# Adder layers on one core: a map over all four images, a ring of seven single tiles, one box sum of the summed channels

## The edit

A map now spans all four images (128 x 4096), with the images 33 rows apart so that a merged map's operations run over one long range of rows. PE's four column groups serve the four images instead of four groups of output channels, so all 64 output channels of an image accumulate in 8 banks during one loop of three turns. The ring holds seven single maps, each freed by its own 8 matmul calls (the trace records two instructions for one call). 23 output channels instead of 16 have two taps folded. Some maps are taken out of the loop: four open the banks (`early`), twenty close them (`late`), a quarter at a time. The channels are summed by PE first, so DVE makes one box sum for all images. The weight sum is a bias of ACT's copy out of PSUM, made in the phase ahead of the layers. The return to the natural layout comes ahead of the statistics in both layers, and scale and bias are applied after it. The top-k phase gives its semaphores back, with a barrier.

```diff
+SLOTS = 7
 
...
+MERGED = 23
+COST_DVE, COST_CHAIN, COST_ACT = 2.2, 4.6, 3.56
+TILE = 4 * 33 * W
+CPROWS = 4 * 33 + 2
+AHEAD = [(16 * q, 2) for q in range(NJ)]
+BEHIND = [(16 * q + 8, 2) for q in range(NJ)]
+
+
+def merged(o):
+
+    return o * MERGED // CH != (o + 1) * MERGED // CH
+
+
+def shared(tiles, dve=0.0, act=0.0):
+
...
+    for o, taps in tiles:
+        if len(taps) > 1 or dve + COST_DVE <= act + COST_ACT:
+            dve += COST_DVE + COST_CHAIN * (len(taps) - 1)
+            out.append((o, taps, "dve"))
+        else:
+            act += COST_ACT
+            out.append((o, taps, "act"))
     return out
+
+
+def adder_tiles():
+
+    tiles = []
+    for o in range(CH):
+        for taps in ([(0, 1), (2,)] if merged(o) else [(0,), (1,), (2,)]):
+            if (o, taps[0]) not in AHEAD + BEHIND:
+                tiles.append((o, taps))
+    return shared(tiles)
+
+
+def late_tiles():
+
+    tiles = [(q, o, tx, ty) for q in range(NJ) for o, tx in (AHEAD[q], BEHIND[q]) for ty in range(3)
+             if ty or (o, tx) not in AHEAD]
+    plan = shared([(o, (tx,)) for _, o, tx, _ in tiles], dve=2 * COST_DVE)
+    return [[(o, tx, ty, plan[n][2]) for n, (r, o, tx, ty) in enumerate(tiles) if r == q] for q in range(NJ)]
 
...
-        phase(top_k)
+        phase(top_k, recycle=True)
...
+            spread, one = sb("spread", [CH, 2, NJ, 8, NI]), sb("one", [CH, 1])
+            w_spread, w_ps, w_taken = sem("w_spread"), sem("w_ps"), sem("w_taken")
             with nc.Block() as blk:
...
+                    for i in range(2):
+                        for q in range(NJ):
+                            c = 256 + NJ * i + q
+                            mm = t.matmul(PS[:, 7, c:c + 1], spread[:, i, q].rearrange("p r i -> p (r i)"), one[:, :],
+                                          start=True, stop=True)
+                    mm.then_inc(w_ps, 1)
...
+                    a.activation(WBIAS[:, :], PS[:, 7, 256:256 + 2 * NJ], ACT.Copy).then_inc(w_taken, 1)
                     gn.act(a, 4, n=1)
...
+                        v.tensor_copy(spread[:, i], total[0:CH, i, :].rearrange("p (q i) -> p q i", i=NI)
+                                      .unsqueeze(2).broadcast_to([CH, NJ, 8, NI]))
+                    v.drain().then_inc(w_spread, 1)
...
+                CP = sb("CP", [128, CPROWS, WP])
+                Z = sb("Z", [128, SLOTS - 1, TILE])
+                last = P2[:, :, :, :].rearrange("p b y x -> p (b y x)")
+                SO = XP[:, :, :, :].rearrange("p b y x -> p (b y x)")
+                padded_sum = SO[:, 0:HP * WP].rearrange("p (y x) -> p y x", x=WP)
+                rowsum = SO[:, HP * WP:HP * WP + HP * W].rearrange("p (y x) -> p y x", x=W)
+                BOX = sb("BOX", [128, PX])
+                box4 = BOX[:, :].rearrange("p (y x) -> p y x", x=W)
                 st6 = sb("st6", [128, NBANK, 6])
...
+                tiles, late = adder_tiles(), late_tiles()
+                flat_late = [t for quarter in late for t in quarter]
+                early = [(o, tx, 0, "act" if q == 1 else "dve") for q, (o, tx) in enumerate(AHEAD)]
+                PER_SLOT = len(tiles) // SLOTS
+                assert len(tiles) % SLOTS == 0
+                first_slot = SLOTS - len(early)
...
+                def tile(slot):
+                    return last[:, 0:TILE] if slot == SLOTS - 1 else Z[:, slot, :]
+
+                def by_image(slot):
+                    return tile(slot).rearrange("p (b f) -> p b f", b=NB)[:, :, 0:PX]\
+                        .rearrange("p b (y x) -> p b y x", x=W)
+
+                def by_row(slot):
+                    return tile(slot)[:, 0:TILE - W].rearrange("p (r x) -> p r x", x=W)
+
+                def seen(ty, tx):
+                    return CP[:, ds(ty, 33 * NB), tx:tx + W].rearrange("p (b y) x -> p b y x", b=NB)[:, :, 0:H]
+
+                def seen_rows(ty, tx):
+                    return CP[:, ds(ty, 33 * NB - 1), tx:tx + W]
+
+                def weight(ty, tx, o):
+                    return ds(ty * 3 * CH + (tx * CH + o), 1)
+
+                def pixels(k):
+                    y = 33 * (k // 2) + 1 + 16 * (k % 2)
+                    return CP[:, y:y + 16, 1:W + 1]
...
+                        t.wait_ge(c_sb, NBANK)
+                        for half in range(2):
+                            for b in range(NB):
+                                mm = t.matmul(PS[32 * b:32 * b + 32, 6 + half, :], K["adder_x"][:, :],
+                                              pixels(2 * b + half), start=True, stop=True, skip_group_check=True)
+                        mm.then_inc(sum_ps, 1)
+
+                        def add_map(slot, o, start=False):
+                            q, i = o // NI, o % NI
+                            for half in range(2):
+                                for b in range(NB):
+                                    c = TILE // NB * b + BANK * half
+                                    mm = t.matmul(PS[32 * b:32 * b + 32, 2 * q + half, :],
+                                                  K["adder_out"][:, 32 * i:32 * i + 32], tile(slot)[:, c:c + BANK],
+                                                  start=start, stop=False, skip_group_check=True)
+                            mm.then_inc(z_free[slot], 1)
+
+                        for n, (o, tx, ty, e) in enumerate(early):
+                            t.wait_ge(z_dve if e == "dve" else z_act, made_early[e][n])
+                            if o // NI == 3:
+                                t.wait_ge(sum_sb, 1)
+                            add_map(first_slot + n, o, start=True)
+                        with t.Fori(0, 3, 1) as ty:
+                            for r, (o, taps, e) in enumerate(tiles):
+                                t.wait_ge(z_dve if e == "dve" else z_act, made(ty, r, e))
+                                add_map(r % SLOTS, o)
+                        n = 0
+                        for q, quarter in enumerate(late):
+                            for o, tx, ty, e in quarter:
+                                t.wait_ge(z_dve if e == "dve" else z_act, last_made(n, e))
+                                add_map(n % SLOTS, o)
+                                n += 1
+                            t.wait_ge(box, 1)
+                            for half in range(2):
+                                t.matmul(PS[:, 2 * q + half, :], K["ident"][:, :],
+                                         BOX[:, BANK * half:BANK * half + BANK], start=False, stop=True,
+                                         skip_group_check=True).then_inc(s_ps, 1)
+
+                        def to_natural(half, images):
+                            for q in range(NJ):
+                                for b in images:
+                                    mm = t.matmul(PS[:, 2 * b + half, :],
+                                                  K["to_nat"][32 * b:32 * b + 32, 128 * q:128 * q + 128],
+                                                  SO[32 * b:32 * b + 32, BANK * (2 * q + half):BANK * (2 * q + half + 1)],
+                                                  start=(q == 0), stop=(q == NJ - 1), skip_group_check=True)
+                            mm.then_inc(nat_ps, 1)
...
+                        t.wait_ge(s_sb, NBANK)
+                        to_natural(0, (1, 2, 3))
+                        to_natural(1, (0, 1, 2, 3))
+                        gn.pe(t, NJ, K["mean_alike"][:, :])
+                        t.wait_ge(normed, 1)
...
+                        mm.then_inc(nat_ps, 1)
+                        t.wait_ge(scaled, 1)
+                        to_natural(0, (0,))
...
+                        def make(slot, ty, tx, o):
+                            a.activation(by_image(slot), seen(ty, tx), ACT.Relu,
+                                         bias=ANf[:, weight(ty, tx, o)]).then_inc(z_act, 1)
+
+                        for n, (o, tx, ty, e) in enumerate(early):
+                            if e == "act":
+                                a.wait_ge(z_free[first_slot + n], 1)
+                                make(first_slot + n, ty, tx, o)
+                        a.wait_ge(sum_ps, 1)
+                        a.wait_ge(ready, 2)
+                        a.activation(padded_sum[:, 1:H + 1, 1:W + 1],
+                                     PS[:, 6:8, :].rearrange("p a (y x) -> p (a y) x", x=W),
+                                     ACT.Copy).then_inc(sum_sb, 1)
+                        with a.Fori(0, 3, 1) as ty:
+                            for r, (o, taps, e) in enumerate(tiles):
+                                if e == "act":
+                                    a.wait_ge(z_free[r % SLOTS], free(ty, r))
+                                    make(r % SLOTS, ty, taps[0], o)
+                        for n, (o, tx, ty, e) in enumerate(flat_late):
+                            if e == "act":
+                                a.wait_ge(z_free[n % SLOTS], last_free(n))
+                                make(n % SLOTS, ty, tx, o)
```

(210 more changed lines are left out.)

96 lines of the change are left out of this document (19 added, 77 removed).

## What the kernel has to compute

```python
def _adder3x3(x, w):
    N, C, H, W = x.shape
    xp = jnp.pad(x, ((0, 0), (0, 0), (1, 1), (1, 1)))
    patches = jnp.stack([xp[:, :, i:i + H, j:j + W] for i in range(3) for j in range(3)], axis=2)
    patches = patches.reshape(N, C * 9, H, W).transpose(0, 2, 3, 1)
    wf = w.reshape(w.shape[0], -1)

    def per_co(wc):
        return -jnp.sum(jnp.abs(patches - wc), axis=-1)
    out = jax.lax.map(per_co, wf)
    return jnp.transpose(out, (1, 0, 2, 3))

out = _adder3x3(_conv3x3(x, conv1_w, stride=1), add1_w)
out = jax.nn.relu(_bn_train(out, bn1_g, bn1_b))     # mean and variance over images and pixels
out = _adder3x3(_conv3x3(out, conv2_w, stride=1), add2_w)
out = _bn_train(out, bn2_g, bn2_b)
return jax.nn.relu(out + x)
```

## Where the time went without the edit

| what | value |
|---|---|
| time, median of 3 (lowest to highest) | 3834.14 us (3830.22 to 3834.15) |
| the profiled execution: its time, its span | 3832.3 us, 3830.5 us |
| PE busy | 3118.5 us, 81% |
| DVE busy | 3042.8 us, 79% |
| ACT busy | 2905.1 us, 76% |
| first layer: ACT's first map, copy out of the second chunk | 589.34 us, 1557.98 us |
| second layer: ACT's first map, DVE's last map | 1608.38 us, 2568 us |

### One profiled run, no edit

How to read it: one execution, slowest core, us unless ns; L and a number is a source line. 1 busy time by engine, 2 the same in 40 slices (tenths; PEclk the granted TensorE clock), 3 DMA queues, 4 the chain that set the end, 5 groups by cost and what they waited for, 6 DMA issues and landing times. The chain is left out here.

```text
span 3830.5 us, 59879 instructions
## 1 busy us (share of the span) xinstructions
PE 3118.5 (81%) x22980; PEld 1192.0 (31%) x22980; DVE 3042.8 (79%) x3268; ACT 2905.1 (76%) x2960; POOL 906.9 (24%) x973
## 2 busy tenths in 40 slices
PE   3777559999999999899999999996576776776665
PEld 2555322333333333233333333332122222222212
DVE  5888659999999999599999999983666656656555
ACT  2777338999999999499999999982456556556564
POOL 2000010000000000000000000000777777777775
PEclk7677679999999999999999999998787887887677
DMA  2200000000000000000000000002122222222211
GB/s 79 85 1 1 1 1 1 2 1 2 1 1 2 1 2 1 1 1 2 1 2 1 1 2 1 2 1 43 53 58 69 58 63 65 57 64 64 58 52 43
DMA packets 104038, 90.48 MB, mean 24 GB/s; under 512 B 84640, under 2 KB 85152, under 8 KB 103744
## 3 DMA queue, kind: packets, MB, share of 16 engines
q0 software_dynamic: 28672, 58.78, 5.5%
q1 hardware_dynamic: 68256, 26.48, 2.7%
q10 hardware_dynamic: 6816, 1.16, 0.2%
HBM read 66.38 MB, written 19.96 MB: 23 GB/s over the span
## 5 line engine op out<-in xcount | busy, mean ns | idle before, releaser
L1467 PE MATMUL PS<-adder_layer_Z,c_second 128*32 128x512 f32 x16896 | 1844.0, 594 | 68.3 <-ACT adder_layer_Z L1520 38.3
L1520 ACT ACTIVATE adder_layer_Z<-adder_layer_CP,AN 128x2048 f32 x984 | 1873.4, 2016 | 30.0 <-PE PS L1467 29.2
L1574 DVE TENSOR_SCALAR adder_layer_Z<-adder_layer_CP,AW 128x2048 f32 x1128 | 1370.4, 1282 | 35.1 <-PE PS L1467 30.5
L1467 PEld LDWEIGHTS PS<-adder_layer_Z,c_second 128*32 128x32 f32 x16896 | 644.3, 110 | 1267.6 <-issue 1191.2
L1943 POOL DMA_INDIRECT sampler_G<-neighbours,sampler_IDX x896 | 855.2, 955 | 342.1 <-issue 272.8
L1581 DVE SCALAR_TENSOR_TENSOR adder_layer_Z<-adder_layer_CP,AW,adder_layer_Z 128x1024 f32<-128x1024 f32 x384 | 476.4, 1282 | 33.5 <-issue 33.5
L2210 ACT ACTIVATE sampler_HY<-PS,G_grids 128x512 f32<-128x512 f32 x512 | 308.5, 685 | 225.3 <-PE PS L2088 139.0
L1988 DVE TENSOR_TENSOR sampler_G<-sampler_G,PS 128x1792 f32<-128x1792 f32 x64 | 129.4, 2021 | 155.9 <-DMA sampler_G<-neighbours,sampler_IDX 151.8
L2097 PE MATMUL PS<-sampler_HXM,G_grids 32*128 32x512 f32 x128 | 96.1, 839 | 192.9 <-DVEq L2021 192.2
L2212 ACT ACTIVATE sampler_HY<-sampler_HY 128x2048 f32<-128x2048 f32 x128 | 244.5, 1910 | 9.3 <-issue 0.7
L1427 POOL MEMSET adder_layer_CP<- 128x4624 f32 x2 | 7.9, 3954 | 1015.2 <-POOLq L1422 1015.1
(11 more groups left out here) (357 smaller groups left out, 2603.3 us busy)
## 6 DMA issues: line engine op xcount, KB each, us to landing
sampler_G<-neighbours,sampler_IDX POOLq DMA_INDIRECT x896
neighbours<-P SPq DMA_DIRECT2D x16, 578.0 KB, 7.1
neighbours<-sampler_HT SPq DMA_DIRECT2D x232, 32.0 KB, 2.0
X<-in_x SPq DMA_DIRECT2D x4, 512.0 KB, 6.5
out<-X SPq DMA_DIRECT2D x8, 256.0 KB, 3.2
W<-in_w SPq DMA_DIRECT2D x1, 896.0 KB, 8.7
c_second<-const_second SPq DMA_DIRECT2D x1, 864.0 KB, 10.2
WB<-in_l SPq DMA_DIRECT2D x1, 864.0 KB, 6.0
```

Source lines behind the costliest of these rows:

```text
L1467: mm = t.matmul(PS[32 * j:32 * j + 32, k, :], K["adder_out"][:, 32 * i:32 * i + 32], Z[:, r % SLOTS, j, c:c + BANK], start=False, stop=Fal ...
L1520: op = a.activation(z(r, j), seen(ch, ty, tx), ACT.Relu, bias=ANf[:, weight(ty, tx, j, i)])
L1574: op = v.tensor_scalar(z(r, j), seen(ch, ty, taps[0]), AWf[:, weight(ty, taps[0], j, i)], 0.0, ALU.subtract, ALU.max)
```

## Forecast, written ahead of the run

Three almost equally full engines (DVE 901, PE 884, ACT 881 us) were to bound each adder layer at about 900 us, 912 with additions instead of 969; 3834 - 114 + 4 (barrier) = 3724 us, range 3690 to 3765.

## On the chip

New time over old: 1.0693, so slower.

The changed kernel takes 4098.85 us (median of 4 runs, 4097.37 to 4101.32) against 3834.11 us before: ratio 1.0693, 95% interval 1.0677 to 1.0709. A gain of 110 us was forecast; the loss is 265 us.

The account below looks back on a forecast made before the run.

Parts of the forecast that it names:

- The forecast's sum: DVE in an adder layer: 189 single maps at 2.25 us and 69 merged at 6.9 us, 901 us in all.
- The second term: Merging instruction of a merged map on DVE: 4.65 us, where four of 1.24 us were 4.96.
- The first term: First operation of a merged map on DVE: 2.25 us, the same as a single map.
- The other side that was named: Adder loops: 138 merged maps each stall the pipeline 1.2 us, 166 us come back, 3890 us; chance of slower 0.04.
- 912: Time of each adder layer in us, instead of 969: 57 us saved, 114 in both.
- 901 + 5: DVE's work in a layer, in us: 901 for single and merged maps, 5 for one added box sum.
- 3.54: Time in us of a 4096-element map on ACT; 249 of them are 881 us a layer.
- 0.80 ns an element: ACT's rate for maps, from its 512 and 2048 element operations (0.685 and 1.91 us).
- The tail: Work outside the adder loops: about even.
- The fixed costs: Adder maps of doubled size: on DVE two fixed costs become one, a single map 2.25 us where twice 1.215 is 2.43.
- 16 x 0.109: PE's time for one map: 16 instructions of 0.109 us; 507 maps are 884 us a layer.
- the barrier behind the top-k phase: Extra barrier after the top-k phase: costs 4 us.

## Looking back

### Why the prediction was wrong

**The main cause.** The first operation of a merged map runs at half rate in the changed kernel: 4574 ns for 4192 elements, where the single map's operation of the same kind takes 2348 ns for 4096. With one row more in both operations, 132 instead of 131, it takes 2415 ns and the kernel 3807.5 us instead of 4098.9. From its start to the next operation a merged map then takes 7.12 us instead of 9.24. There are 138 such maps in the two layers, and 138 x 2.12 us is 293 us; 291 came back.

**What the shape has to do with it.** The operation reads 131 rows of 32 out of rows that are 34 long and writes them to rows that touch one another. With 132 rows it runs at full rate; with 131 rows on both sides and outputs that do not touch (31 of 32 columns, one column left out), it takes 2345 ns for 4061 elements, full rate too. Among these shapes slow was only an odd count of source rows against output rows that touch. The last run shortens the rows together with taking them apart, and no run does one without the other. The Trainium skill states a rule in "VectorE: DVE Perf Modes", section "Mode 2×_2P — use both read ports for one tensor": an fp32 operation with one tensor source, with source and output in SBUF, gets two results a cycle when the outermost dimensions of source and output are even, or odd and equal. The two fast shapes here agree, and the slow one does if the touching rows of its output count as one run of 4192. That is how I read it; no row of a trace shows the form that the engine sees. The 2345 ns show more: 4061 elements cost what 4096 do (2348 ns). "Vector Engine (DVE) Microarchitecture Reference", section 5.1, in the Trainium skill, says the first port takes the larger half of an odd outermost count. By that I estimate 66 of the 131 rows, 66 x 31 = 2046 elements, against 2048 in a single map: the trace agrees.

**The step that failed.** The forecast's sum took a merged map at 6.9 us, from a first operation at the single map's 2.25 us and a merging one at 4.65. The second term was close (4.50 us from its start to the next operation). The first term failed: it was 4.74 us, with the 0.17 us until the merging one starts. So the 69 merged maps of a layer took 638 us of DVE instead of 476, and DVE's work in a layer came to 1078 us where 906 were forecast. In the kernel before, the first operation of a merged map took 128x2048 like a single one, in [2, 32, 32] out of the padded images, and ran at the single one's speed; the change puts the images 33 rows apart so that one long range of rows, gap rows included, serves all four, and 4 x 33 - 1 is odd. The element count was carried over into the forecast, the shape was not read.

**The other side that was named** was the ring: PE takes maps in strict order, and seven slots may be too few while DVE is long at a merged map, which was priced at 166 us. The changed kernel's profile looks like that at first: in the rows of six of the seven slots PE was idle for 198 us until merging operations ended, ACT for 309 us until PE freed slots. But with the same ring and the same order, and only the row count even, these are 64 us and 75 us, and a layer takes 2 to 4 us more than DVE's work and the closing account for (below). The waits were mostly DVE's slowness, seen from its neighbours.

**The plan made it dearer.** The sharing of single maps between DVE and ACT is fixed by a cost table written for 6.8 us a merged map. With 9.24 us DVE had 1078 us of work a layer and ACT 246 x 3.62 = 891. With merging put at 6.97 us in that table instead of 4.6, and the slow operation kept, the kernel took 3991.0 us: 108 of the 265 us came back. The rest stays as long as the slow operation does.

**What would have been left of the forecast.** With the rate restored the kernel gains 24 us, 0.67% (3807.5 us against 3831.8; 95% interval of the ratio 0.9916 to 0.9949), not the 110 us forecast, so the slow operation is not all that the forecast missed. The trace of that run gives 950 and 948 us for the two layers where 912 were forecast for each. DVE needs 69 x 7.12 + 192 x 2.265 + 5.4 = 932 us, where 901 + 5 were summed: each merged map is 0.2 us dearer, as it includes the 0.17 us between its two operations and the added row, and there are three more single maps. The closing adds 14 us, from DVE's last map at 1533 us to the end of the copy out at 1547: PE adds the last quarter's five maps before the last two banks can be copied. ACT's map took 3.62 us, not 3.54, without being the bound: the forecast's 0.80 ns an element came from a 512-element operation that reads PSUM and a 2048-element one that does not, and from 2048 to 4096 elements the maps themselves show (3.62 - 1.90)/2048 = 0.84 ns.

**The tail was not even.** The forecast took the work between the layers as unchanged. From the copy out of the first layer to the first map of the second 59 us pass instead of 48, and 10 of these 11 us lie before PE starts the next convolution. In the kernel before, 28 matmul instructions of the return to the natural layout started beside the copy out of PSUM (at 1557.87 us, the copy at 1557.98); now the return starts behind the whole copy, and its last part is longer:

```profile
1691.51 7.14 PE L1556 MATMUL PS<-XP,c_second 32*128 32x512 f32 x56 [0.78 <-ACT XP L1611]
...
1701.87 1.86 PE L1569 MATMUL PS<-adder_layer_gn_scale,c_second 32*128 32x1 f32 x8 [1.53 <-DVEq L1680]
1703.60 1.84 PE L1569 MATMUL PS<-adder_layer_gn_bias,c_second 32*128 32x1 f32 x8
1705.72 7.19 PE L1556 MATMUL PS<-XP,c_second 32*128 32x512 f32 x8 [0.28 <-ACTq L1616]
```

The first 56 matmul instructions, spread over four groups of rows, take 7.14 us; the last 8, all for one image and so on one group of rows, take 7.19 us, at a granted clock of 0.50 from 1702 to 1716 us (1.2 GHz, the lower of its two levels), after PE had waited 0.99 and 1.53 us for the statistics. Before, four instructions stood there, 1.97 us, also at 0.50. No run takes these parts one by one.

**What held, and what only seemed to.** The fixed costs do shrink with doubled maps: a single map on DVE takes 2.27 us against twice 1.215, an ACT map 3.62 against twice 1.90. PE adds five maps in 8.79 us when it is fed, 1.76 us each, as forecast (16 x 0.109). The layers start 5 us later where 4 us were forecast for the barrier behind the top-k phase, but that is luck: no row shows the 4 us, and the last matmul of the top-k phase, ahead of the barrier, already starts 5.4 us later (423.46 us against 418.07). From its last operation in that phase to its first in the next, with the barrier between, DVE sat idle for 4.66 us; without it, 4.12. The top-k phase ran at a mean granted clock of 0.63 against 0.68; why is open.

### What to carry to other kernels

When a change gives a fast operation a new shape, read the shape and not only the element count: an even outer count on both sides, or the same odd count, before any sum by elements. Padding by one row that nobody reads cost the second operation of a merged map 0.03 us here and saved the first 2.16. And when a static plan shares work between engines, one wrong entry in its table costs twice: the work itself and the idle neighbour.

### What was not expected of the hardware

- The doubled rate of DVE depends on the row count: 4574 ns for 131 rows of 32 into rows that touch, 2415 ns for 132, 2345 ns for 131 rows of 31 into rows that do not touch.
- The granted TensorE clock was 1.00 (2.4 GHz, the higher of its two levels) in the loop before. Its mean was 0.94 in the changed kernel, where PE waited again and again for merged maps (up to 5 us at a time in the stretch looked at), so part of that loop ran at the lower level, and it was 1.00 again with 132 rows. As DVE was the bound, the lower clock cost nothing that shows: the maps of the first layer took 1083 us for 1078 us of DVE work.
